# Second layer of attention in couples of steps: both turns, both scores, then both products with values

### What is the reference?

```python
# L1_attn: latent keys and values
kv_latent = x @ Wkv_down.T
k = (kv_latent @ Wk_up.T).reshape(b, t, N_HEADS, HEAD_DIM)
v = (kv_latent @ Wv_up.T).reshape(b, t, N_HEADS, HEAD_DIM)
attn = softmax(einsum('bqhd,bkhd->bhqk', q, k) * scale)
out = einsum('bhqk,bkhd->bqhd', attn, v).reshape(b, t, N_HEADS * HEAD_DIM) @ Wo.T
# L1_ffn: attention whose values and outputs are mixed from 5 experts
wv = topk_mask(x @ Ws, 2) * sigmoid(x @ Ws)
v = einsum('bthe,btek->bhtk', wv, einsum('btd,edk->btek', x, Wv))
attn = einsum('bhij,bhjd->bihd', softmax(einsum('bhid,bhjd->bhij', q * scale, k)), v)
out = einsum('bthe,bthk,ekd->btd', mask_o, attn, Wo)
```

### Which lines change?

Steps are taken in couples (s, s + 1): turn s, slots 1 and 2 of s, turn s + 1, slot 1 of s + 1, both scores, both products with values, slots 3 and 4 of s, slots 2 to 4 of s + 1. `attend` waits for the copies of turned banks only in the tail. VectorE, ScalarE and TensorE follow the same order; GpSimd keeps its own. `spread` uses `transpose` in place of a product with the identity.

```diff
--- before.py
+++ after.py
@@ -1323,6 +1323,11 @@
             if part in parts:
                 parts[part](v, i, 0)
 
+    def twos():
+        for r in range(TAIL):
+            for s in range(0, STEPS, 2):
+                yield r, s
+
     def steps():
         for r in range(TAIL):
             for s in range(STEPS):
@@ -1518,8 +1523,8 @@
                 bank = item(v, "spread_in")
                 pe.wait_ge(sems["rs"], v.next("rs"))
                 for j in range(NT):
-                    ins = pe.matmul(bank[:, j * P:(j + 1) * P],
-                                    RB[:, 2 * j:2 * j + 2, :].rearrange("p h d -> p (h d)"), ident[:], start=True, stop=True)
+                    ins = pe.transpose(bank[:, j * P:(j + 1) * P],
+                                       RB[:, 2 * j:2 * j + 2, :].rearrange("p h d -> p (h d)"), ident[:])
                 ins.then_inc(sems["item_a"], 1)
 
             def heads1(v, pair, b):
@@ -1563,15 +1568,16 @@
                         ins = pe.transpose(TP[h2][:, m * P:(m + 1) * P], PR[s % 2][h2][:, m * P:(m + 1) * P], ident[:])
                     ins.then_inc(sems["turned_" + way], 1)
 
-            def attend(v, r, pair, m):
+            def attend(v, r, pair, m, last):
 
                 kind, b = RUNS[r]
                 if m == 0:
                     if v.all_due("ot"):
                         pe.wait_ge(sems["ot"], v.value)
-                    for way in "da":
-                        if v.all_due("in_" + way):
-                            pe.wait_ge(sems["in_" + way], v.value)
+                    if last:
+                        for way in "da":
+                            if v.all_due("in_" + way):
+                                pe.wait_ge(sems["in_" + way], v.value)
                     if kind == 2:
                         pe.wait_ge(sems["vh"], v.next("vh", 2))
                 if kind == 1 and pair == 0 and m == 0:
@@ -1596,16 +1602,25 @@
             begin(v, parts)
             scores(v, 0, 0)
             scores(v, 0, 1)
-            for r, s in steps():
-                if r < TAIL:
-                    turn(v, r, s)
-                carry(v, parts, r, s, 1)
-                if ahead(r, s):
-                    scores(v, *ahead(r, s))
+            for r, s in twos():
+                turn(v, r, s)
+                carry(v, parts, r, s, 1, 2)
+                turn(v, r, s + 1)
+                carry(v, parts, r, s + 1, 1)
+                for at in (ahead(r, s), ahead(r, s + 1)):
+                    if at:
+                        scores(v, *at)
                 rr, pair = behind(r, s)
-                if rr >= 0 and rr < TAIL and (r < TAIL or s < NT):
-                    attend(v, rr, pair, s % NT)
-                carry(v, parts, r, s, 2, 3, 4)
+                if rr >= 0:
+                    attend(v, rr, pair, s % NT, False)
+                    attend(v, rr, pair, s % NT + 1, False)
+                carry(v, parts, r, s, 3, 4)
+                carry(v, parts, r, s + 1, 2, 3, 4)
+            for s in range(NT + 1):
+                carry(v, parts, TAIL, s, 1)
+                if s < NT:
+                    attend(v, TAIL - 1, PAIRS1 - 1, s, True)
+                carry(v, parts, TAIL, s, 2, 3, 4)
 
         @block.scalar
         def _(act):
@@ -1677,13 +1692,18 @@
             begin(v, parts)
             numerators(v, 0, 0)
             numerators(v, 0, 1)
-            for r, s in steps():
-                if r < TAIL:
-                    turned(v, r, s)
-                carry(v, parts, r, s, 1)
-                if ahead(r, s):
-                    numerators(v, *ahead(r, s))
-                carry(v, parts, r, s, 2, 3, 4)
+            for r, s in twos():
+                turned(v, r, s)
+                carry(v, parts, r, s, 1, 2)
+                turned(v, r, s + 1)
+                carry(v, parts, r, s + 1, 1)
+                for at in (ahead(r, s), ahead(r, s + 1)):
+                    if at:
+                        numerators(v, *at)
+                carry(v, parts, r, s, 3, 4)
+                carry(v, parts, r, s + 1, 2, 3, 4)
+            for s in range(NT + 1):
+                carry(v, parts, TAIL, s, 1, 2, 3, 4)
 
         @block.vector
         def _(dve):
@@ -1861,16 +1881,24 @@
             begin(v, parts)
             peak(v, 0, 0)
             peak(v, 0, 1)
-            for r, s in steps():
-                if r < TAIL:
-                    turned(v, r, s)
-                carry(v, parts, r, s, 1)
-                if ahead(r, s):
-                    peak(v, *ahead(r, s))
+            for r, s in twos():
+                turned(v, r, s)
+                carry(v, parts, r, s, 1, 2)
+                turned(v, r, s + 1)
+                carry(v, parts, r, s + 1, 1)
+                for at in (ahead(r, s), ahead(r, s + 1)):
+                    if at:
+                        peak(v, *at)
                 rr, pair = behind(r, s)
-                if s % NT == 1 and 0 <= rr < TAIL:
+                if s % NT == 0 and rr >= 0:
                     shares(v, rr, pair)
-                carry(v, parts, r, s, 2, 3, 4)
+                carry(v, parts, r, s, 3, 4)
+                carry(v, parts, r, s + 1, 2, 3, 4)
+            for s in range(NT + 1):
+                carry(v, parts, TAIL, s, 1)
+                if s == 1:
+                    shares(v, TAIL - 1, PAIRS1 - 1)
+                carry(v, parts, TAIL, s, 2, 3, 4)
 
         @block.gpsimd
         def _(pool):
```

### What does the profiler show before the change?

How to read it: one execution, slowest core, us unless ns; L and a number is a source line. 1 busy time by engine, 2 the same in 40 slices (tenths; PEclk the granted TensorE clock), 3 DMA queues, 4 the chain that set the end, 5 groups by cost and what they waited for, 6 DMA issues and landing times. The chain is left out here.

```text
span 2945.6 us, 31726 instructions
## 1 busy us (share of the span) xinstructions
PE 2437.2 (83%) x10259; PEld 1143.9 (39%) x10259; DVE 1901.8 (65%) x3077; ACT 1690.7 (57%) x2384; POOL 1929.2 (65%) x1920
## 2 busy tenths in 40 slices
PE   5667777777877777764988999999999999999995
PEld 2222323332323232232555444444444444444442
DVE  4798989898979897821333564656556564656554
ACT  0678888888888889920221545454444544454351
POOL 5455587877777778856775018575657475764776
PEclk8668787878787877776999999999999999999998
DMA  2000000000100000163996000000000100000000
GB/s 99 6 9 1 17 15 17 15 17 15 15 17 15 17 8 17 17 111 66 284 268 154 14 1 1 1 15 8 15 8 1 22 1 22 1 8 1 8 1 14
DMA packets 92452, 98.99 MB, mean 34 GB/s; under 512 B 20320, under 2 KB 88032, under 8 KB 92256
## 3 DMA queue, kind: packets, MB, share of 16 engines
q1 hardware_dynamic: 66544, 69.80, 8.9%
q0 software_dynamic: 25712, 26.90, 4.7%
HBM read 69.98 MB, written 26.67 MB: 33 GB/s over the span
## 5 line engine op out<-in xcount | busy, mean ns | idle before, releaser
L948 POOL TENSOR_TENSOR TT<-TT,SS 128x512 f32<-128x512 f32 x512 | 651.9, 1309 | 216.3 <-ACT SS L877 215.8
L1648 ACT ACTIVATE PR<-S,NM 128x512 f32<-128x512 f32 x512 | 347.6, 684 | 492.5 <-DVE NM L1816 492.3
L1816 DVE TENSOR_REDUCE NM<-S 128x2 f32<-128x1024 f32 x256 | 313.1, 1223 | 293.0 <-PE S L1552 292.2
L700 DVE TENSOR_SCALAR TT<-SC 128x1024 f32<-128x1024 f32 x256 | 311.7, 1218 | 80.2 <-POOL TT L948 44.7
L447 PE MATMUL OB<-TT,VAL 128*17 128x512 f32 x1024 | 343.8, 774 | 4.8 <-ACT TT L885 4.8
L953 POOL DMA_INDIRECT slot_tokens<-TID,IDX x256 | 260.0, 1016 | 130.6 <-issue 79.6
L702 DVE SCALAR_TENSOR_TENSOR SS<-SC,TT 128x1024 f32<-128x1024 f32 x256 | 313.6, 1225 | 20.6 <-issue 1.8
L1581 PE MATMUL OT<-TT,VN 128*64 128x512 f32 x1024 | 278.3, 622 | 20.5 <-ACT TT L1654 16.7
L1552 PE MATMUL S<-TT 64*128 64x512 f32 x1024 | 292.1, 646 | 0.7 <-ACT TT L1617 0.7
L1563 PEld LDWEIGHTS TP<-ident,PR 128*128 128x128 f32 x2048 | 226.9, 141 | 149.7 <-issue 121.0
L1563 PE MATMUL TP<-ident,PR 128*128 128x128 f32 x2048 | 275.4, 277 | 10.1 <-DVE TT L1821 8.7
(11 more groups left out here) (272 smaller groups left out, 4168.6 us busy)
## 6 DMA issues: line engine op xcount, KB each, us to landing
TT<-w_gu SPq DMA_DIRECT2D x64, 384.0 KB
TT<-w_dn SPq DMA_DIRECT2D x64, 128.0 KB
XL<-x SPq DMA_DIRECT2D x8, 512.0 KB
rows<-XL SPq DMA_DIRECT2D x8, 512.0 KB
slot_tokens<-TID,IDX POOLq DMA_INDIRECT x256
TT<-w_dn SPq DMA_DIRECT2D x64, 64.0 KB
XS<-stream SPq DMA_DIRECT2D x8, 512.0 KB, 3.8
out<-XS SPq DMA_DIRECT2D x8, 512.0 KB, 2.9
```

The costliest lines, as they stand in the source:

```text
L700: dve.tensor_scalar(tt[:, :, mt, :], SC[mt % 2][:], 0.0, None, ALU.max)
L948: ins = pool.tensor_tensor(tt, tt, ss, ALU.add)
L1648: act.activation(PR[s % 2][h2][:], S[s % 2][:, h2, :], ACT.Exp, bias=NM[:, s % 2, h2:h2 + 1], accum_out=SM[:, pair % 2, j, h2:h2 + 1]).the ...
L1816: dve.tensor_reduce(NM[:, s % 2, :], S[s % 2][:], AX, ALU.max, negate=True).then_inc(sems["peak"], 1)
```

### How long did it take before?

| What | Value |
|---|---|
| Median time | 2932.53 us |
| Span of the profiled execution | 2945.6 us |
| TensorE (PE) busy | 2437.2 us, 83% |
| VectorE (DVE) busy | 1901.8 us, 65% |
| ScalarE (ACT) busy | 1690.7 us, 57% |
| GpSimd (POOL) busy | 1929.2 us, 65% |
| Scores (L1552) x1024 | 292.1 us, 646 ns each |
| Products with values (L1581) x1024 | 278.3 us, 622 ns each |
| Transposes of numerators (L1563) x2048 | 275.4 us, 277 ns each |

### Faster or slower?

The kernel now needs 0.59% more time.

The kernel with the change takes 2954.03 us, the median of 5 runs (2950.02 to 2957.17), against 2932.53 us (2927.82 to 2944.59, 5 runs) for the kernel before. The ratio is estimated at 1.0059, with a 95% interval of 1.0037 to 1.008: slower by 0.6%, where 0.8% faster was forecast.

A forecast was written before the change was run, and what follows sets the result against it. TensorE was taken to set the pace in the second layer, busy 234.01 of a typical 250 us. Gains of 75 us less 50 us added left 25 us gained: 2908 us predicted, range 2868 to 2952 us.

The forecast's parts named there:

- Scores and products in twos: On TensorE, two steps' scores in a row save 0.20 us per couple, products with values 0.16 us: 26 and 20 us.
- Spread by transposes: On TensorE, a spread takes 1.06 us where four transposes take 0.60 us: 0.46 us in each of 32, 15 us.
- The wait ahead of the products: TensorE's wait ahead of the products with values stood for 19.3 us idle, of which 14 us were counted back.
- Small pieces next to each other: Even step's slots 1 and 2 share a bank; the second waits for copying out: some 58 neighbours, 45 us added.
- The turns' waits for the copy of the turn ahead: With nothing between a couple's turns, the second waits for the first's copy: estimated 0.35 us each, about 5 us added.
- The strongest way to the other side: ScalarE copies a turn only after four exponentials; TensorE waits 0.5 us more per couple, 64 us: 2970 us; no separate chance.
- the sum of what was added: TensorE's added waits in the second layer: 45 us for the shared bank plus about 5 us for turn copies, 50 us.

### Why was the prediction wrong?

Forecast were 2908 us from 75 us gained and 50 us added; measured were 2954.03 us, against 2932.53 us for the kernel before. By the rows of the two profiles 78 us were gained, and 84 us were added in place of 50 us: 33 us more of waits for the normalized tokens, 11 us of slow products behind them, 34 us of other waits for the shared bank and 6 us for copies of turns. That makes 6 us more; the second layer took 18.7 us more in these profiles, 6 us of it in the last products, and for some 7 us no row was found.

**The main cause, which the sum did not have:** the chain that prepares the next batch came too late. Taking steps in couples puts VectorE's statistics behind two maxima instead of one (2 us later) and brings TensorE to the turning of the normalized tokens 3 us sooner after the token sum: two sets of scores and products in couples (3.8 us) lie between, where three lay one by one (6.2 us), and the dropped wait ahead of the products (1.5 us there) gave way to one of 1.0 us for their copy. The chain through VectorE and GpSimd had fitted almost exactly before. Now TensorE waits 4.5 us in each of six runs. With two other places, whose waits grew from 8.0 to 13.9 us, that is 40.9 us in all against 8.0 us. With that one turning moved behind the products of its couple, the kernel took 2920.75 us, 33.3 us less, and with the statistics moved forward instead it took 2923.04 us, 31.0 us less; either of them is faster than the kernel before (by ratios of 0.9957 and 0.9962, both clear of noise). The single profiles show 24 and 26 us of this in the second layer (6 of the 26 in its last products); where the rest lies is not known.

**Its companion:** around one standing still (2176.9 to 2181.4 us) the granted clock of TensorE was 1.00 from 2170 to 2176 us, 0.95 on average from 2176 to 2181.4 us, and 0.64 from there to 2190 us: a mix of 2.4 and 1.2 GHz. The scores there took 3.79 us in place of 1.99 us. With the gap filled by useless products the clock was 1.00 there, the scores took 1.99 us and the kernel 2945.45 us, 8.6 us less than with the change as it is. The Trainium skill says in "TensorE: Matmul & The Clock Gate", section "What's actually happening", that the throttled state is the default and activity releases it; the filled gap agrees.

**Scores and products in twos: right.** Forecast were 0.20 and 0.16 us saved in each of 128 couples; the trace shows 2 x 1.06 - 1.92 = 0.20 us and 2 x 1.01 - 1.86 = 0.16 us, 46 us in all. The Trainium skill says in "TensorEngine Tiling (Array Packing)", section "Key Properties", that a change of tiling mode drains TensorE; the trace agrees in so far as each of the two kinds, of unlike tile shapes, costs less when more of it follows in a row (0.86 in place of 1.06 us for a step's scores). A drain itself is seen in no row.

**Spread by transposes: right in kind, a little too large.** From start to start 0.99 us became 0.56 us, 0.43 us in each of 32, 14 us.

**The wait ahead of the products: too large.** Its 18.3 us went, but with this and the transposes alone, steps one by one, the kernel took 2915.83 us, 19.8 us less than the kernel before beside it. Counted for the two were 29 us, 14 us of it for the wait. Behind the dropped wait stood another for the same products' bank, 6.7 us, and two of the shared bank's waits grew by 7 us together, so that TensorE's waits in all fell by 4 us.

**Small pieces next to each other: right in kind, somewhat too large.** Forecast were 45 us. By the rows, waits for the shared bank other than for the normalized tokens rose from 25 us to 59 us, so by 34 us. The turns' waits for the copy of the turn ahead rose from 5.9 us to 12.3 us, where 5 us was forecast.

**The strongest way to the other side** was put in the wrong place: 0.5 us for ScalarE in every couple, 64 us. Between 1700 and 2850 us TensorE's waits hold none for ScalarE's copy of a turn; the loss came from VectorE and GpSimd, in six places.

So the failed step is the sum of what was added: the additions were sought only in waits between pieces on TensorE and its shared bank, while the change moves the order of VectorE too, and with it the start of a chain of about 10 us that ends in TensorE. That term, which the sum did not have, measured 33 us of waits and 11 us of slow products.

What the couples themselves are worth: with the late chain mended they stand at 2920.75 us, against 2915.83 us for steps one by one with the other two parts. Their 46 us are spent again on waits: TensorE's add up to about 100 us between 1700 and 2850 us in that kernel, against 53 us with steps one by one. Over the ten runs between the first and the last of the six places, the profiles show 800.1 us before, 806.0 us with the change, 785.9 us with the turning moved, and 787.2 us with steps one by one and the two other parts. So in the middle of the layer couples with a mended chain gain 1 us against single steps, and what they lose lies at its two ends, some 6 us of it in the last products of the profiled execution. With the even step's second slot put behind the products the kernel took 2955.58 us; the bank waits fell, and waits for the copy of a turn rose from 12.3 to 43.6 us, 0.8 us each time on average, where the prediction had put 0.35 us.

### What carries over to other kernels?

Before regrouping the steps of one engine, list every chain that leaves it and comes back, with its slack: the time from the piece that starts it to the piece that needs it, less the length of the chain on the other engines. Regrouping changes the slack of each by whole steps, at both ends, though no busy time changes. And when a regrouping comes out slower, look for one large wait among the many small: moving a single piece by a slot took off more here (33 us) than the whole change had added (21.5 us).

### What did the runs show of the hardware?

A step's scores, or its products with values, cost 0.20 or 0.16 us more from start to start with another shape behind them than with their like behind them. A standing still of TensorE of some 4.5 us cost 1.6 us more behind it in five of six cases and 3.0 us in the sixth, through the granted clock. After the last long wait (14.1 us, in every kernel), the final products ran slow or fast from one profile to the next: twelve of them took 6.38 us in four of the five profiles with couples, and 3.44 us in the fifth, that with the earlier statistics, and in both profiles without couples. This is worth some 6 us in a single run. Whether the couples have a part in it is not shown; what decides it was not tried.
